# Gate products with the tokens held, and the four value groups placed elsewhere

**Trace summary.** How to read it: one execution, slowest core, us unless ns; L and a number is a source line. 1 busy time by engine, 2 the same in 40 slices (tenths; PEclk the granted TensorE clock), 3 DMA queues, 4 the chain that set the end, 5 groups by cost and what they waited for, 6 DMA issues and landing times.

```text
span 469.1 us, 8137 instructions
## 1 busy us (share of the span) xinstructions
PE 404.5 (86%) x2436; PEld 333.8 (71%) x2444; DVE 355.5 (76%) x1168; ACT 279.7 (60%) x687; POOL 182.5 (39%) x189
## 2 busy tenths in 40 slices
PE   0757999999977699999999999678888789989994
PEld 0434777777635399999999999356676678879773
DVE  5726799999977367678676776168998789989985
ACT  1348988888424257566656753235765378688670
POOL 4310234877877200000000000488885366566620
PEclk9996999999975699999999999979999989999998
DMA  8997022111100424554646430222100000000014
GB/s 247 322 330 235 18 97 86 45 49 50 38 20 28 140 69 146 175 179 138 218 123 206 143 119 29 73 77 57 33 17 2 0 3 0 1 0 0 1 39 141
DMA packets 34135, 43.32 MB, mean 92 GB/s; under 512 B 4802, under 2 KB 28990, under 8 KB 34096
## 3 DMA queue, kind: packets, MB, share of 16 engines
q1 hardware_dynamic: 28768, 34.94, 23.7%
q0 software_dynamic: 3728, 7.86, 5.1%
q10 hardware_dynamic: 1600, 0.05, 0.2%
HBM read 34.46 MB, written 11.53 MB: 98 GB/s over the span
## 4 chain that ended last, share of the span: by engine, by line
PE 40%; DVE 18%; issue 15%; POOL 14%; ACT 8%; DMA 3%; DVEq 1%; SPq 1%; POOLq 0%; ACTq 0%
POOL gath L498 6%; PE bank L1516 5%; PE bank L1732 5%; PE bank L1734 4%; PE bank L1733 4%; PE bank L1591 3%; DVE w_lo L1143 3%; PE bank L1606 3%; POOL slots_dram L475 3%; PE bank L1579 2%; PE bank L1752 2%; PE bank L1751 2%; PE bank L1750 2%; POOL small L463 2%; DVE yb L1400 2%
## 5 line engine op out<-in xcount | busy, mean ns | idle before, releaser
L498 POOL DMA_INDIRECT gath<-experts_dram,dest x32 | 34.5, 1079 | 151.2 <-DMA experts_dram<-y_sb 143.3
L1516 PE MATMUL bank<-ident,scratch 128*128 128x128 f32 x112 | 22.9, 316 | 29.5 <-DVE scratch L879 13.6
L463 POOL TENSOR_TENSOR small<-small,mhalf 128x8 f32<-128x8 f32 x16 | 26.7, 1668 | 48.2 <-DVE small L1038 48.0
L1606 PEld LDWEIGHTS bank<-v_aug,scratch 128*128 128x128 f32 x256 | 33.1, 191 | 15.8 <-issue 9.2
L1732 PE MATMUL bank<-xT_hi,w_hi 128*128 128x320 f32 x128 | 41.8, 326 | 2.1 <-issue 1.1
L1516 PEld LDWEIGHTS bank<-ident,scratch 128*128 128x128 f32 x112 | 13.3, 155 | 40.1 <-issue 14.7
L728 ACT ACTIVATE h_ring<-bank,b_cur 128x320 f32<-128x320 f32 x64 | 33.0, 528 | 14.6 <-PE bank L1734 13.3
L1750 PE MATMUL bank<-h_hi,w_hi 128*128 128x320 f32 x128 | 40.3, 315 | 0.0
L1733 PE MATMUL bank<-xT_lo,w_hi 128*128 128x320 f32 x128 | 40.2, 314 | 0.0
L1734 PE MATMUL bank<-xT_hi,w_lo 128*128 128x320 f32 x128 | 40.2, 314 | 0.0
L509 POOL TENSOR_TENSOR hg_lo<-xnT,hg_hi 128x512 fp32r<-128x512 f32 x24 | 31.0, 1296 | 23.2 <-ACT hg_hi L767 23.2
(11 more groups left out here) (213 smaller groups left out, 1255.6 us busy)
## 6 DMA issues: line engine op xcount, KB each, us to landing
w_raw<-in_L_ffn_w SPq DMA_DIRECT2D x16, 1024.0 KB, 5.5
slots_dram<-zero_row POOLq DMA_DIRECT2D x1, 2560.0 KB, 14.3
ctxT<-in_ctx_T SPq DMA_DIRECT2D x4, 512.0 KB, 8.4
ctx_tok<-in_ctx SPq DMA_DIRECT2D x4, 512.0 KB, 10.5
xin<-slots_dram SPq DMA_DIRECT2D x8, 256.0 KB, 5.2
experts_dram<-y_sb SPq DMA_DIRECT2D x8, 256.0 KB, 4.8
xres<-in_x SPq DMA_DIRECT2D x3, 512.0 KB, 9.1
wraw<-in_qweights_T SPq DMA_DIRECT2D x6, 256.0 KB
```

Of the source, the lines that this page charges most:

```text
L498: pool.indirect_dma_start(out=gath[:, b % 4, k, :], out_offset=None, in_=experts_dram[:, :], in_offset=bass.IndirectOffsetOnAxis(ap=dest[: ...
L1516: return pe.transpose(dst, src, ident[0:n, 0:n])
L1606: ins = mm(bank[4 + b % 2][:, hh * HA:(hh + 1) * HA], cmat[:, u % 2, h, :], v_aug[:, b % 2, hh, :], start=True, stop=True)
```

**Timings so far.**

| what | us |
|---|---|
| median of 3 runs (lowest to highest) | 471.97 (469.51 to 472.54) |
| the profiled execution's own time | 470.87 |
| its span in the profile | 469.1 |
| TensorE busy | 404.5 (86%) |
| VectorE busy | 355.5 (76%) |
| ScalarE busy | 279.7 (60%) |
| GpSimd busy | 182.5 (39%) |

**Reference program.**

```python
x = x + mlstm(layernorm(x), ctx, ctx, igate_kernel, igate_bias, fgate_kernel, fgate_bias)
x = x + moe(layernorm(x), ...)            # 8 experts, 2 of them per token, capacity 640 slots
x = x + attention(layernorm(x), ctx, Wq, bq, Wv, bv)
x = x + qlora_ffn(layernorm(x), ...)      # 3 blocks

def mlstm(q, k, v, ...):                  # 8 heads of 32; k = v = ctx
    xin = concatenate([q, k, v], axis=-1) # 768 features
    ig = xin @ igate_kernel + igate_bias  # [16, 128, 8]
    fg = xin @ fgate_kernel + fgate_bias
    ...

def attention(query, value, ...):
    q = query @ Wq + bq
    v = value @ Wv + bv
    return softmax(q @ v.T) @ v
```

**Change tried.** The gate kernels come as one array of 16 columns. For each sequence four products with its tokens held (two of ctxT, two of xnT) add up in bank 7; the copies, their biases and the summing products are gone, and VectorE adds the two biases, from `cols`, later. The loads of ctxT come behind all of x, and that of cols ahead of ctx_tok. Value group 0 moves to where group 1 was, and group 1 behind the last expert, so that three groups stand there; their banks and the waits on them change with it.

```diff
             for g in range(NG):
                 t = 2 if g == 0 else g * G
                 sp.dma_start(xres[:, t:(g + 1) * G, :], ...)
+            for g in range(NG):
                 sp.dma_start(ctxT[:, :, g * GT:(g + 1) * GT], ...)
+            sp.dma_start(cols[:, :], columns).then_inc(cols_in, 16)
             for g in range(NG):
                 sp.dma_start(ctx_tok[:, g * G:(g + 1) * G, :], ...)
-            sp.dma_start(cols[:, :], columns).then_inc(cols_in, 16)
...
-            pool.memset(gk_raw[:, :, :], 0.0).then_inc(gk_zeroed, 1)
-            pool.memset(gate_bias[:, :], 0.0).then_inc(gk_zeroed, 1)
...
-            act.wait_ge(gk_zeroed, 2)
-            act.dma_start(gk_raw[:, :, 0:NH], igate_kernel...)   # and three more
+            act.dma_start(gk_raw[:, :, :], gate_kernels.rearrange("(c p) h -> p c h", p=P)).then_inc(gk_in, 16)
...
             for t in range(NB):
                 copy_xT(t)
-                if t % G == 2 and t >= G:
-                    copy_gates(t // G - 1)
-            copy_gates(NG - 1)
...
-            step(vec.tensor_copy(lf, fg))
+            step(vec.tensor_scalar(lf, fg, cols[:, GF:GF + 1], None, ALU.add))
...
-            vec.tensor_tensor(key_gate, ig, fsum, ALU.subtract).then_inc(gsum_ready, 1)
+            vec.scalar_tensor_tensor(out=key_gate, in0=ig, scalar=cols[:, GI:GI + 1], in1=fsum,
+                                     op0=ALU.add, op1=ALU.subtract).then_inc(gsum_ready, 1)
...
-            def gates(g):                     # four products of 512 columns, gate kernels held
-            def turn_gates(g):                # four products of 16 columns, that sum the strips
+            def gates(t):
+                pe.wait_ge(ctxT_in[t // G], 16)
+                if t == 0:
+                    pe.wait_ge(gkctx_ready, 1)
+                pe.wait_ge(x_copied, t + 1)
+                at, ts = t * 2 * NH, slice(t * P, (t + 1) * P)
                 for k in range(2 * DC):
+                    kernel, acts = (gk_ctx, ctxT) if k < DC else (gk_raw, xnT)
+                    ins = mm(bank[7][:, at:at + 2 * NH], acts[:, k % DC, ts], kernel[:, k % DC, :],
+                             start=(k == 0), stop=(k == 2 * DC - 1))
+                ins.then_inc(gates_tok_done, 1)
+            begun = 0
             for t in range(NB):
                 turn_x(t)
-                if t >= G and t % G == 1:
-                    gates(t // G - 1)
-                if t >= G and t % G == 3:
-                    turn_gates(t // G - 1)
-            gates(NG - 1)
-            turn_gates(NG - 1)
+                for u in range(begun, t - 3 if t < 2 * G else t - 1):
+                    gates(u)
+                    begun = u + 1
+            for u in range(begun, NB):
+                gates(u)
...
-        VT_BANK = (4, 2, 2, 0)
+        VT_BANK = ((2, 3), (2, 3), (0, 1), (7, 5))
...
             def attn_values(g):
                 if g == 0:
                     pe.wait_ge(attnw_in, 32)
-                    pe.wait_ge(heads_copied, NB)
-                elif g == 1:
                     pe.wait_ge(c_ready, 2 * NB)
-                elif g == 2:
+                elif g < NG - 1:
                     pe.wait_ge(relu_ready, E * FC)
+                else:
+                    pe.wait_ge(yT_ready, E * DC)
+                    pe.wait_ge(row_ready, E * MT)
...
-                if i == NB + 1:
-                    attn_values(0)
...
             weight(5)
-            attn_values(1)
+            attn_values(0)
...
+            attn_values(1)
             attn_values(2)
             attn_values(3)
```

More of the change, by code:

```diff
@@ L27, with mega_kernel @@
 MASKED = -1.0e30
-def mega_kernel(nc, x, ctx, ctx_T, igate_kernel, igate_bias, fgate_kernel, fgate_bias, gate_w, gate_b,
+def mega_kernel(nc, x, ctx, ctx_T, gate_kernels, gate_w, gate_b,
                 w1, w2, Wq, Wv, qweights_T, scales_T, biases, lora_a, lora_b_T, columns, out):
     NB, S, D = x.shape
-    NH = igate_kernel.shape[1]
+    NH = gate_kernels.shape[1] // 2
     HD = D // NH
@@ L94, in mega_kernel @@
         wT_lo = sb("wT_lo", [P, NL, DC, D], F32R)
[L96 to L100, removed]
+        gk_raw = sb("gk_raw", [P, 3 * DC, 2 * NH])
+        gk_ctx = sb("gk_ctx", [P, DC, 2 * NH])
         router_w = sb("router_w", [P, DC, E])
@@ L111, in mega_kernel @@
         B2 = BV + DC
-        NROWS = B2 + E * DC
+        GI, GF = B2 + E * DC, B2 + E * DC + 1
+        NROWS = GF + 1
         cols = sb("cols", [P, NROWS])
@@ L139, in mega_kernel @@
         rstd2 = sb("rstd2", [P, 2])
-        gates_sb = place("gates_sb", mixed, [P, 2, GT])
         gates_tok = sb("gates_tok", [P, 2 * NH, NB])
@@ L271, in mega_kernel @@
         x_turned, x_copied = sem("x_turned"), sem("x_copied")
-        gkctx_ready, gates_done, gates_copied = sem("gkctx_ready"), sem("gates_done"), sem("gates_copied")
+        gkctx_ready = sem("gkctx_ready")
         gates_tok_done, gates_tok_copied, gates_turned, split_ready = (
@@ L281, in mega_kernel @@
         qblk_ready, vaug_ready = [sem("qblk_even"), sem("qblk_odd")], sem("vaug_ready")
-        gk_zeroed = sem("gk_zeroed")
         maxb_done, qk_done, exp_done, qblk_zeroed, c_ready, cv_done, heads_copied = (
@@ L595, in copy_vT @@
                 for o in range(DC):
-                    nc.scalar.activation(vT[:, o, g * GT:(g + 1) * GT], bank[VT_BANK[g] + o][:, :], ACT.Identity,
+                    nc.scalar.activation(vT[:, o, g * GT:(g + 1) * GT], bank[VT_BANK[g][o]][:, :], ACT.Identity,
                                          bias=cols[:, BV + o:BV + o + 1]).then_inc(vT_copied, 1)
@@ L692, in _ @@
                     ffn_weight(i - NB - 1)
-                if i == NB + 2:
-                    copy_vT(0)
                 if i == NB + 4:
@@ L702, in _ @@
             ffn_weight(5)
-            copy_vT(1)
+            copy_vT(0)
             def slots_hi(e):
@@ L767, in split_h @@
                     nc.scalar.copy(hg_hi[:, g % 2, c, :], hT[:, c, g * GT:(g + 1) * GT]).then_inc(hg_hi_ready, 1)
+            copy_vT(1)
             copy_vT(2)
@@ L905, in _ @@
             link(vec.tensor_scalar(head_sel[:, :], head_sel_p[:, :], -1.0, None, ALU.mult))
-            vec.tensor_reduce(gate_sum[:, :], ident[:, :].rearrange("p (k r) -> p r k", r=STRIP)[:, 0:2 * NH, :],
-                              AX.X, ALU.add).then_inc(gkctx_ready, 1)
             for g in range(NG):
@@ L913, in _ @@
                 if g == 0:
-                    dve.wait_ge(gk_in, 64)
+                    dve.wait_ge(gk_in, 16)
                     vec.tensor_tensor(gk_ctx[:, :, :], gk_raw[:, DC:2 * DC, :], gk_raw[:, 2 * DC:3 * DC, :],
@@ L955, in _ @@
             gmax, fabs, lf, fl, fsum, key_gate, fm, lim = (gsc[:, k, :] for k in (1, 2, 0, 4, 5, 6, 7, 0))
-            step(vec.tensor_copy(lf, fg))
+            dve.wait_ge(cols_in, 16)
+            step(vec.tensor_scalar(lf, fg, cols[:, GF:GF + 1], None, ALU.add))
             settle()
@@ L1527, in turn_x @@
                 ins.then_inc(x_turned, 1)
-            def gates(g):
[L1531 to L1537, removed]
-                for k in range(2 * DC):
[L1539 to L1542, removed]
-            def turn_gates(g):
[L1546 to L1550, removed]
+            def gates(t):
[4 more added lines that the diff above has]
+                at, ts = t * 2 * NH, slice(t * P, (t + 1) * P)
+                for k in range(2 * DC):
+                    kernel, acts = (gk_ctx, ctxT) if k < DC else (gk_raw, xnT)
[3 more added lines that the diff above has]
+            begun = 0
             for t in range(NB):
                 turn_x(t)
-                if t >= G and t % G == 1:
-                    gates(t // G - 1)
-                if t >= G and t % G == 3:
-                    turn_gates(t // G - 1)
-            gates(NG - 1)
-            turn_gates(NG - 1)
+                for u in range(begun, t - 3 if t < 2 * G else t - 1):
[3 more added lines that the diff above has]
+                gates(u)
             pe.wait_ge(gates_tok_copied, 1)
@@ L1644, in attn_values @@
                     pe.wait_ge(attnw_in, 32)
-                    pe.wait_ge(heads_copied, NB)
-                elif g == 1:
                     pe.wait_ge(c_ready, 2 * NB)
-                elif g == 2:
+                elif g < NG - 1:
                     pe.wait_ge(relu_ready, E * FC)
+                else:
+                    pe.wait_ge(yT_ready, E * DC)
+                    pe.wait_ge(row_ready, E * MT)
                 for o in range(DC):
                     for c in range(DC):
-                        ins = mm(bank[VT_BANK[g] + o][:, :], wv_sb[:, c, o * P:(o + 1) * P], ctxT[:, c, g * GT:(g + 1) * GT],
+                        ins = mm(bank[VT_BANK[g][o]][:, :], wv_sb[:, c, o * P:(o + 1) * P], ctxT[:, c, g * GT:(g + 1) * GT],
                                  start=(c == 0), stop=(c == DC - 1))
@@ L1709, in turn_slots @@
                     if first:
-                        pe.wait_ge(vT_copied, DC)
```

(14 more changed lines are left out.)

**Outcome.** New time over old: 1.0186, so slower.

The changed kernel takes 481.31 us (480.13 to 481.41, 4 runs) beside 472.25 us (469.51 to 474.97, 4 runs) of the kernel before measured with it: a ratio of 1.0186, 95% interval 1.0125 to 1.0248. It is slower by about 9 us. The runs of some kernels here fall into two groups some microseconds apart; ratios are over the lower group, and where a profile is one of the upper group the text says so.

The account below looks back on a forecast made before the run. Two stretches were taken to set any change in the end: the gate products ahead of the first attention (-0.5 us) and the routing tail (-2.2 us), with 0 behind the experts. Sum -2.7 us, 469.2 us, range 466.0 to 472.6.

Parts of the forecast that it names:

- the gate products of each sequence: Ahead of the first attention: 64 products with tokens held, estimated 0.85 to 0.95 us a sequence, 13.6 to 15.2 us for sixteen.
- the turns of x between them: Among the gate products ahead of the first attention: turning estimated at some 3 us in all.
- The stretch from the first gate product to VectorE's copy of the finished gates: Ahead of the first attention: 17 to 18 us without a pause, ending at 31 to 32 us; counted as -0.5 us.
- The pace of the products: Gates: 0.85 to 0.95 us a sequence, from eight held-token instructions taking 1.06 us (16 columns) and 0.81 us (33) before.
- The way to the slower side: Gate products wait for ctxT until 15.5 us, run at 1.06 us a sequence, end 3.4 us late: 475 us; chance 0.06.
- The earlier start: Start: second x group no longer queues behind a 512 KB ctxT group, worth 1.7 us; gates start near 14 us.
- The routing tail: Ahead of the experts: without value group 0 before the logits, GpSimd's 2.15 us wait for VectorE should go, -2.2 us.
- The third value group behind the last expert: Behind the experts: a third group adds 3.5 us within TensorE's 6.32 us idle time, ends near 304.6 us: 0 us.

Follow-up runs that it names:

- run 77: Not a run's label but a count: 77 of the 81 unread products, ahead of the gates' copy, in the changed kernel with four behind each sequence's gates; 478.64 us.

**Why the prediction was wrong.**

The forecast was 469.2 us, a gain of 2.7 us, in a range of 466.0 to 472.6; measured were 481.3 us. One term was mis-sized, and it is the main cause of the outcome: the gate products of each sequence (four, of two instructions each) with the turns of x between them. The products were priced at 0.85 to 0.95 us a sequence, and took 1.52 to 1.71 us; the turns were priced at some 3 us in all, and took 5.6 us (11 pairs of 0.51 us). The reason is that TensorE went through all of them at the lower level of its clock. The stretch from the first gate product to VectorE's copy of the finished gates was to take 17 to 18 us and took 30.9 us, which puts the copy at 44.34 us where 31 to 32 us were expected, and 32.06 us was the time before.

What shows the clock as the cause: runs of the changed kernel in which TensorE was given extra products of 512 columns whose result nobody reads. With twelve of them ahead of the gates, one run had the eight gate instructions of a sequence in 0.81 us at a granted clock of 1.00, and in 1.57 us after it fell to 0.50. With four of them behind each sequence (and 17 ahead) the clock stayed at 1.00, the eight took 0.81 us throughout, and the copy of the gates came at 41.96 us in place of 44.34, though TensorE had run 77 products more by then (478.64 us beside 481.31). With each of the four products of a sequence written to a bank of its own, so that none added to another, the pace stayed at 1.57 us (481.16 us).

Point by point:

- *The pace of the products.* It was taken from the kernel before, where eight instructions with tokens held took 1.06 and 0.81 us. Both were measured while TensorE had just run products of 512 columns, at the upper level. The change took away exactly those at the start (the gate products of 512 columns) and left turns and products of 16 columns. The old profile held the warning in its chain of waits, where the turns (L1516) and the gate products (L1540) each appear with two durations:

```profile
15.52 1.12 PE bank L1516 x4
16.63 1.86 PE bank L1540 x8
...
21.23 0.48 PE bank L1516 x4
21.71 1.00 PE bank L1540 x8
```

  Four turn instructions took 1.12 us at 15.52 us, and 0.48 us at 21.23 us, after the first gate products (512 columns), which themselves took 1.86 us at first and 1.00 us the next time. TensorE started low there too, and those products stood between the two paces.
- *The way to the slower side* was seen as a late arrival of ctxT, with 1.06 us a sequence, 475 us. ctxT, the transposed context, was not late: the products began at 13.46 us. Slower it was, but by the pace alone, which this estimate also took from the upper clock.
- *The earlier start* held: gates near 14 us forecast, 13.46 us measured. VectorE began the statistics of the second x group at 7.26 us without waiting for it; before, it waited until 9.75 us. That is 2.5 us, where 1.7 were estimated.
- *The routing tail* held as to the wait: with value group 0 gone from it, the pause of 2.15 us of GpSimd went to 0.28 us. With the value groups alone moved it went as well (0.28 us, 470.61 us, ratio 0.997, interval 0.9914 to 1.0026); with the gates alone changed it stayed (2.29 us, 484.00 us). The worth of it, priced at 2.2 us, came out at less. From the copy of the gates to the first product of expert 0 the change took 1.6 us less (128.84 and 130.42 us), and about 1.0 us of that was given back, as the products of expert 0 ran 5.9 us at half clock in place of 3.6 (2.3 us x (1 - 0.15 / 0.27)). That the clock would take part of the gain was in no term of the forecast. Why it stayed low longer is open: it did so for 2.8 to 6.0 us in the eight profiled kernels with the groups moved, and for 3.6 us in both with the old places.
- *The third value group behind the last expert* held: forecast 3.5 us more TensorE time hidden in its idle time, measured 10.46 us for three groups (7.03 for two before) with 2.82 us of idle time left.

The Trainium skill, "TensorE: Matmul & The Clock Gate", section "What's actually happening", states that the throttled clock is the default and that activity releases it. The traces agree as to the start: the pace there was the low one in the kernel before (1.12 us for four turn instructions) and in the change, and it rose ahead of the gates' end only in kernels that ran products of 512 columns there. Work without a pause did not release it in the change, in 31 us.

Left open: which mix of products holds the clock up. With one and with two unread products a sequence the times fall into two groups (468.4 to 472.9 and 483.7 to 486.6 us with one behind each sequence and eight ahead of the first turn; 471.9 and 481.0 to 484.9 us with one and 13 ahead; 470.6 to 475.2 and 489.3 to 492.0 us with two and 13 ahead), and only runs of the upper groups were profiled; that the clock held in the lower ones fits their times but was not seen. None of these kernels is shown to be faster than the kernel before: the ratios are 0.9998 and 1.0022 over the lower groups of the first and the third, and 1.0125 with four a sequence. The 2.5 us that the change gained behind the experts lie within what runs of the same code differ by there (173.3 to 177.1 us).

**What to carry to other kernels.**

Before a duration is moved from one place of a profile to another, look at the clock of both places: the same instruction cost 0.10 us at the upper and 0.20 us at the lower level here. A change that replaces a few long products by many short ones can remove the work behind which the engine's clock rose, as here, so price the new products at both levels and take the lower one as the rival. At the start of a kernel read the clock from the durations of a known instruction, such as a turn, as well as from the granted clock's row.

**What the runs showed of the hardware.**

- TensorE stayed at the lower level for 31 us in which it was busy without a pause, with products of 16 columns and turns of 128; it was up by 56.84 us, behind products of 512 columns (two fp32 instructions of that size took 1.83 us at 54.50 us and 1.02 us at 56.84 us).
- The granted clock read 1.00 in stretches where every duration was that of 0.50, as long as the trace held no change of it: 13 to 44 us of the change, with turn pairs at 0.67 us that take 0.67 us at a recorded 0.50 and 0.38 us in the run whose clock stayed up. So the mean over the span misleads as well: it reads 0.958 for the change and 0.946 for the kernel before, though the change was the one that stayed low through its gates. The Trainium skill, "TensorE: Matmul & The Clock Gate", section "Seeing it yourself", warns that the clock's events in a trace can be unreliable; this case agrees.
- At the upper level a product of 16 columns with 128 x 128 fp32 weights newly loaded costs 0.10 us an instruction (0.81 us for eight, two to a product), at the lower one 0.20 (1.57 us). With 12 products of 512 columns ahead of the gates the clock was up for the first two sequences of such products, and fell at about 16 us, in the third, without a pause of the engine.
